# An attention LSTM's recurrence re-laid: scores in four column groups, new orders on three engines

## The edit

Pair p of scores goes to the partitions from 32·(p % 4) on, with a stationary of 8 columns in place of 32, so consecutive score matmuls stand in four different column groups of TensorE; maximum, exponential and transpose then work on 128 partitions, and the first copy after the transpose picks the right columns out. The embedding gates of both halves are one set of matmuls with 64 moving columns, half of the set in each half-step, with gates in banks by the parity of the time step. The attention matmuls run part by part, smallest need first. `keep_warm` is gone. The sums come in five pieces (was four). New orders: TensorE projects before anything else in a half-step; VectorE does the first sum before the copies of alpha, and the last two after the attention's splits; ScalarE does the last tanh after the gates' tanh. The loops hold four half-steps in place of two.

```diff
-        SUMS = ((0, 2), (2, 4), (6, 3), (9, 7))
+        SUMS = ((0, 3), (3, 4), (7, 3), (10, 3), (13, 3))
 ...
-            def gates(h, which, parts):
-                for g in range(4):
+            def gates(tp, which, width, at, parts, some):
+                for g in some:
                     for a, b in PRODUCTS:
-                        nc.tensor.matmul(bank[4 + h][:, g * HB:(g + 1) * HB],
+                        nc.tensor.matmul(bank[4 + tp][:, g * B + at:g * B + at + width],
                                          wx3[:, which, a, g * D:(g + 1) * D], parts(b), start=False,
                                          stop=False, skip_group_check=True)
-            def keep_warm(count):
-                for _ in range(count):
-                    nc.tensor.matmul(bank[7][:, 0:4 * B], b1p[:, :], gsel[:, :, :].rearrange("p g b -> p (g b)"),
-                                     start=True, stop=True, skip_group_check=True)
+            def gates_embedded(t, tp, some):
+                gates(tp, EMB, B, 0, lambda b: e3[:, b, bass.ds(t * B, B)], some)
+            def gates_state(h, tp, some):
+                gates(tp, STA, HB, h * HB, lambda b: st3[:, h, b, :], some)
+            def masked(h):
+                nc.tensor.matmul(bank[2 + h][:, 0:P], own[:, 0:P], own[:, P:2 * P], start=True, stop=False,
+                                 skip_group_check=True)
             def scores(k, h, chunks):
 ...
-                        b = h * HB + 2 * p
-                        last = nc.tensor.matmul(bank[2 + h][0:HB, 0:P], vrow[:, B - 2 - 2 * p:B - 2 - 2 * p + HB],
+                        b, j, i = h * HB + 2 * p, p % 4, p // 4
+                        last = nc.tensor.matmul(bank[2 + h][32 * j:32 * j + 8, 0:P], vrow[:, 6 - 2 * i:14 - 2 * i],
                                                 ex[:, b:b + 2, :].rearrange("p b t -> p (b t)"),
-                                                start=False, stop=p == HB // 2 - 1)
+                                                start=False, stop=i == 3, skip_group_check=True)
 ...
-            def step(k, h, then):
-                gates_state(k, h)
-                turned(k, h)
-                if then is not None:
-                    project(k + 1, 1 - h)
-                    keep_warm(3)
-                    gates_known(k + 1, 1 - h, then)
-                    scores(k + 1, 1 - h, (0,))
-                attention(k, h)
-                if then is not None:
-                    scores(k + 1, 1 - h, (1, 2))
-                gates_attention(k, h)
-                if then is not None:
-                    scores(k + 1, 1 - h, (3,))
+            def step(k, h, t, tp, more=True, later=True):
+                if more:
+                    project(k + 1, 1 - h)
+                pe.wait_ge(s_st, START + 5 * k + 5)
+                pe.wait_ge(s_tz, START + k)
+                gates_state(h, tp, (0, 1))
+                turned(k, h)
+                gates_state(h, tp, (2, 3))
+                if more:
+                    masked(1 - h)
+                if later:
+                    if h == 0:
+                        gates_bias(1 - tp)
+                    gates_embedded(t + 1, 1 - tp, (2 * h, 2 * h + 1))
+                attention(k, h, 2)
+                if more:
+                    scores(k + 1, 1 - h, (0,))
+                attention(k, h, 1)
+                attention(k, h, 0)
+                if more:
+                    scores(k + 1, 1 - h, (1, 2))
+                gates_attention(k, h, tp)
+                if more:
+                    scores(k + 1, 1 - h, (3, 4))
 ...
             def step(k, h, t, tp, more=True):
                 act.wait_ge(s_mx, START + k + 1)
+                nc.scalar.activation(al[:, h, :], bank[2 + h][:, 0:P], ACT.Exp, bias=nmx[:, h:h + 1])\
                     .then_inc(s_al, 1)
                 if more:
-                    tanhs(k + 1, 1 - h)
+                    tanhs(k + 1, 1 - h, range(NC - 1))
                 act.wait_ge(s_z, START + k + 1)
+                nc.scalar.activation(tz[:, h, :, :], z, ACT.Tanh).then_inc(s_tz, 1)
+                if more:
+                    tanhs(k + 1, 1 - h, (NC - 1,))
 ...
+                if more:
                     sums(k + 1, 1 - h, (0,))
+                dve.wait_ge(s_alT, START + k + 1)
 ...
                 if more:
-                    sums(k + 1, 1 - h, (1, 2))
+                    sums(k + 1, 1 - h, (1,))
                 dve.wait_ge(s_asum, START + k + 1)
                 nc.vector.reciprocal(rs[:, h, :], bank[h][:, P:P + HB]).then_inc(s_rs, 1)
                 if more:
-                    sums(k + 1, 1 - h, (3,))
+                    sums(k + 1, 1 - h, (2,))
 ...
                 atc.ended()
+                if more:
+                    sums(k + 1, 1 - h, (3, 4))
```

More of the change, by code:

```diff
@@ L299, in build @@
         Wh = sbr1("Wh", [P, D])
-        vrow = sbr1("vrow", [P, 2 * B - 2])
+        vrow = sbr1("vrow", [P, 14])
         b_att = sbr1("b_att", [P, 1])
@@ L307, in build @@
         gsel = sbr1("gsel", [P, 4, B], BF16)
-        own = sbr1("own", [2, B + P], BF16)
+        own = sbr1("own", [2, 2 * P], BF16)
         ones = sbr1("ones", [P, P], BF16)
@@ L319, in build @@
         unit = sbr1("unit", [P, HB])
-        nmx = sbr1("nmx", [HB, 2])
+        nmx = sbr1("nmx", [P, 2])
         al = sbr1("al", [P, 2, P])
@@ L1253, in project, with gates_bias @@
                 nc.tensor.matmul(bank[h][:, 0:HB], Wh[:, :], state[:, h, :], start=True, stop=True).then_inc(s_hw, 1)
[L1255 to L1262, removed]
+            def gates_bias(tp):
+                nc.tensor.matmul(bank[4 + tp][:, 0:4 * B], b1p[:, :], gsel[:, :, :], start=True, stop=False,
+                                 skip_group_check=True)
[5 more added lines that the diff above has]
+                nc.tensor.matmul(bank[2 + h][:, 0:P], own[:, 0:P], own[:, P:2 * P], start=True, stop=False,
+                                 skip_group_check=True)
             def scores(k, h, chunks):
@@ L1268, in scores @@
                     for p in range(n0, n0 + count):
-                        b = h * HB + 2 * p
-                        last = nc.tensor.matmul(bank[2 + h][0:HB, 0:P], vrow[:, B - 2 - 2 * p:B - 2 - 2 * p + HB],
+                        b, j, i = h * HB + 2 * p, p % 4, p // 4
+                        last = nc.tensor.matmul(bank[2 + h][32 * j:32 * j + 8, 0:P], vrow[:, 6 - 2 * i:14 - 2 * i],
                                                 ex[:, b:b + 2, :].rearrange("p b t -> p (b t)"),
-                                                start=False, stop=p == HB // 2 - 1)
+                                                start=False, stop=i == 3, skip_group_check=True)
                 if NC - 1 in chunks:
                     last.then_inc(s_sc, 1)
-            def gates_state(k, h):
-                pe.wait_ge(s_st, START + 5 * k + 5)
-                gates(h, STA, lambda b: st3[:, h, b, :])
             def turned(k, h):
@@ L1282, in turned, with attention, gates_attention @@
                 nc.tensor.transpose(bank[h][:, 0:P], al[:, h, :], ident[:, :]).then_inc(s_alT, 1)
[L1284 to L1289, removed]
-                out3 = bank[2 + h][:, P:P + 3 * HB].rearrange("p (c b) -> p c b", c=3)
-                for p in range(HB // 2):
[L1292 to L1299, removed]
+            def attention(k, h, part):
+                out3 = bank[2 + h][:, P:P + 3 * HB].rearrange("p (c b) -> p c b", c=3)
+                pe.wait_ge(s_alc, START + 4 * k + (4, 3, 1)[part])
+                if part == 0:
+                    for other in range(3):
+                        last = nc.tensor.matmul(bank[h][:, P:P + HB], ones[:, :], alpha3[:, h, other, :],
+                                                start=other == 0, stop=other == 2)
+                    last.then_inc(s_asum, 1)
+                for p in range(HB // 2):
+                    last = nc.tensor.matmul(
+                        out3[:, 0:3 - part, 2 * p:2 * p + 2], ctx3[:, part, h * HB // 2 + p, :],
+                        alpha3[:, h, 0:3 - part, 2 * p:2 * p + 2], start=part == 2 and p == 0, stop=part == 0,
+                        skip_group_check=True)
+                if part == 0:
+                    last.then_inc(s_attn, 1)
+            def gates_attention(k, h, tp):
                 for b, step in ((0, 2), (1, 5), (2, 6)):
@@ L1304, in gates_attention @@
                         for a in range(3 - b):
-                            last = nc.tensor.matmul(bank[4 + h][:, g * HB:(g + 1) * HB],
+                            at = g * B + h * HB
+                            last = nc.tensor.matmul(bank[4 + tp][:, at:at + HB],
                                                     wx3[:, ATT, a, g * D:(g + 1) * D], at3[:, h, b, :], start=False,
@@ L1308, in gates_attention @@
                 last.then_inc(s_z, 1)
-            def step(k, h, then):
-                gates_state(k, h)
-                turned(k, h)
-                if then is not None:
```

(71 more changed lines are left out.)

## The program it belongs to

```python
f_proj = jnp.einsum('bnf,fa->bna', feats, Wf) + b_att
def step(carry, embed_t):
    h0, c0 = carry
    e = jnp.tanh(f_proj + (h0 @ Wh)[:, None, :])
    scores = jnp.einsum('bna,a->bn', e, v)
    alpha = jax.nn.softmax(scores, axis=-1)
    attn = jnp.einsum('bn,bnf->bf', alpha, feats)
    x = jnp.concatenate([embed_t, attn], axis=1)
    h0n, c0n = _lstm_cell(x, h0, c0, W_ih0, W_hh0, b_ih0, b_hh0)
    h1, c1 = _lstm_cell(h0n, h0n, c0n, W_ih1, W_hh1, b_ih1, b_hh1)
    return ((h0n, c0n), h1)
(_, _), outs = jax.lax.scan(step, (h0, c0), jnp.swapaxes(embeddings, 0, 1))
```

## Baseline

| what | value |
|---|---|
| time, median of 3 (lowest to highest) | 2420.09 us (2416.07 to 2421.11) |
| profiled execution's own time, by its span | 2414.7 us |
| one half-step of the recurrence, steady state | 8.29 us, 128 of them |
| PE busy in the whole span | 1962.7 us (81%) |
| VectorE (DVE) busy in the whole span | 1380.9 us (57%) |
| ScalarE (ACT) busy in the whole span | 868.5 us (36%) |
| score matmuls, L1270, all 128 half-steps | 520.2 us busy, 4096 records (two per fp32 matmul) |
| chain that ended last, share of PE | 73%, of it L1270 21% |

### Profiler output for the unedited kernel

One profiled execution on the slowest core, in us unless ns is written; L12 is line 12 of the kernel. 1 busy time (PEld: TensorE's weight loads), 2 busy tenths in 40 slices (PEclk: granted clock), 3 DMA queues, 4 the chain that ended last, 5 costly groups with the idle time before them and its releaser, 6 DMA issues.

```text
span 2414.7 us, 72822 instructions
## 1 busy us (share of the span) xinstructions
PE 1962.7 (81%) x26508; PEld 1581.8 (66%) x26557; DVE 1380.9 (57%) x4375; ACT 868.5 (36%) x1888; POOL 536.5 (22%) x962
## 2 busy tenths in 40 slices
PE   4499838772799999999999999999459999606990
PEld 1399715541688888888888888887225555306990
DVE  3466664546666666666666666665765666442343
ACT  1211112424333433433343343333433333306880
POOL 0155514050111111111111111111012222045135
PEclk9555569995899999999999999999779999758995
DMA  4000013114000000000000000000000000304113
GB/s 151 16 24 24 19 55 85 39 48 153 1 0 0 0 0 0 0 0 0 0 0 0 0 0 0 0 0 1 0 0 0 0 0 0 87 29 129 54 47 91
DMA packets 72455, 63.62 MB, mean 26 GB/s; under 512 B 13419, under 2 KB 62960, under 8 KB 72162
## 3 DMA queue, kind: packets, MB, share of 16 engines
q1 hardware_dynamic: 66274, 50.59, 6.8%
q0 software_dynamic: 6144, 12.60, 1.8%
HBM read 37.60 MB, written 25.56 MB: 26 GB/s over the span
## 4 chain that ended last, share of the span: by engine, by line
PE 73%; DVE 10%; ACT 5%; issue 5%; POOL 3%; DMA 1%; DVEq 1%; SPq 1%; ACTq 1%; POOLq 0%
PE bank L1270 21%; PE bank L1293 6%; PE bank L1665 5%; PE bank L673 4%; PE bank L1305 4%; PE bank L1240 3%; PE bank L2014 3%; PE bank L2002 3%; PE bank L1704 2%; ACT al L1404 2%; PE bank L699 2%; PE bank L1282 2%; PE bank L1247 2%; DVE nmx L1501 2%; PE bank L1692 1%
## 5 line engine op out<-in xcount | busy, mean ns | idle before, releaser
L1270 PE MATMUL bank<-ctxT,vrow 128*32 128x128 f32 x4096 | 520.2, 275 | 0.1
L1270 PEld LDWEIGHTS bank<-ctxT,vrow 128*32 128x32 f32 x4096 | 417.0, 110 | 16.0 <-ACT ctxT L1400 0.5
L1400 ACT ACTIVATE ctxT<-ctxT 128x256 f32<-128x256 f32 (+3 forms) x512 | 308.7, 626 | 312.3 <-DVE ctxT L1494 312.3
L1494 DVE TENSOR_TENSOR ctxT<-fT,bank 128x256 f32<-128x256 f32 (+3 forms) x512 | 331.5, 668 | 0.8 <-PE bank L1253 0.8
L1613 POOL TENSOR_TENSOR hT<-state,unit 128x32 f32 x128 | 32.2, 251 | 864.3 <-DVE state L1553 864.3
L1293 PE MATMUL bank<-alpha,ctx 128*128 128x6 bf16 (+2 forms) x6144 | 171.4, 164 | 0.0
L1293 PEld LDWEIGHTS bank<-alpha,ctx 128*128 128x128 bf16 x6144 | 162.7, 95 | 0.0
L1665 PE MATMUL bank<-kblk,qst 128*64 128x512 f32 x256 | 129.9, 626 | 7.9 <-issue 7.9
L1931 POOL TENSOR_TENSOR kblk<-kT,headmask 128x1024 f32<-128x1024 f32 x32 | 65.0, 2032 | 298.6 <-PE bank L1665 191.6
L1539 DVE SCALAR_TENSOR_TENSOR ca<-tz,Call 128x32 f32<-128x32 f32 x128 | 24.6, 192 | 180.7 <-ACT tz L1409 180.7
L673 PE MATMUL bank<-hT,kblk 128*128 x512 | 115.1, 419 | 6.2 <-issue 5.3
(11 more groups left out here) (335 smaller groups left out, 3591.6 us busy)
## 6 DMA issues: line engine op xcount, KB each, us to landing
scratch_slots<-land SPq DMA_DIRECT2D x2, 2560.0 KB, 14.9
scratch_outs<-sortT SPq DMA_DIRECT2D x4, 1280.0 KB, 6.1
wexp<-in_wexp SPq DMA_DIRECT2D x1, 4112.0 KB
vraw<-in_ctx SPq DMA_DIRECT2D x64, 64.0 KB, 2.3
wexp<-in_wexp SPq DMA_DIRECT2D x1, 3072.0 KB, 10.9
scratch_slots<-sortd SPq DMA_DIRECT2D x1, 3072.0 KB, 12.6
sortd<-scratch_slots SPq DMA_DIRECT2D x4, 768.0 KB, 8.2
scratch_outs<-sortd SPq DMA_DIRECT2D x4, 768.0 KB, 4.1
```

The costliest lines, as they stand in the source:

```text
L1270: last = nc.tensor.matmul(bank[2 + h][0:HB, 0:P], vrow[:, B - 2 - 2 * p:B - 2 - 2 * p + HB], ex[:, b:b + 2, :].rearrange("p b t -> p (b t) ...
L1400: nc.scalar.activation(e, e, ACT.Tanh).then_inc(s_ex, 1)
L1494: nc.vector.tensor_tensor(ex[:, bs, :], fT[:, bs, :], bank[h][:, 2 * n0:2 * (n0 + count)].unsqueeze(2).to_broadcast([P, 2 * count, S]), AL ...
```

## Forecast, written ahead of the run

TensorE bounds the recurrence before, VectorE's order after: its work and waits make 7.2 to 7.3 us, forecast 7.35 a half-step. Saving 0.94 us times 128, some 120 us, from 2420 gives 2300 us, range 2245 to 2390.

## On the chip

Change in run time: +3.3%.

The changed kernel takes 2497.77 us (median of 4, 2496.91 to 2498.97) against 2420.6 us (median of 4); the ratio on record is 1.0327, interval 1.0311 to 1.0342. The profiled execution's span is 2497.1 us, and its mean granted clock over the whole span 0.655 where it was 0.879. The granted clock is the share of full speed that TensorE is given: 1.00 is 2.4 GHz and 0.50 is 1.2 GHz.

A forecast was written before the change was run, and what follows sets the result against it.

The forecast's parts named there:

- the clock would stay full: TensorE in the recurrence keeps full clock; rival: mostly half clock, about 9 us a half-step, 2510 us, one chance in ten.
- the fillers were 0.3 to 0.5 us to be won: In each half-step, dropping the three fillers takes 0.3 to 0.5 us of work from TensorE.
- column groups overlap two- to threefold: Consecutive score matmuls on TensorE overlap, taking 2.0 to 2.6 us off 3.9; rival: no overlap, about 8.1 us, 2396 in all.
- the embedding gates save about 0.35 us: In each half-step, half of the embedding gates' matmuls go from TensorE, about 0.35 us.
- 7.35 us at full clock, by VectorE's work and four waits: Half-step: VectorE's 5.21 us plus 0.1, waits for projection 0.55, gates' tanh 0.5, last scores 0.3, chains of splits 0.6.
- no longer the bound: TensorE in a half-step needs only about 5.0 to 5.6 us after the change, leaving VectorE's order to set the time.

## Looking back

### Why the prediction was wrong

It forecast 2300 us (2245 to 2390) and a gain; the kernel takes 2497.77 us. The main cause is the clock: through the recurrence TensorE is granted 1.2 GHz (0.50) where the kernel before had 2.4 GHz (1.00), and a mean half-step takes 8.90 us in place of 8.27. With eight wide matmuls of no use (fillers) in each half-step, put only where TensorE waits, the same re-laid kernel kept a clock of 0.99, its mean half-step was 7.78 us, and it took 2356.32 us, 2.6% less than before. The half clock so costs at least (8.90 − 7.78) × 127 = 142 us, and the re-laying at full clock gains (8.27 − 7.78) × 127 = 62 us. "At least", since fillers cost something themselves: with three more of them in each half-step a half-step took 0.14 us longer.

- **That the clock would stay full: wrong, and this is the step that failed.** The forecast named the case, with 9 us per half-step and 2510 us; that was close to the 8.90 and 2497.77 measured, in part by luck, as no working led to the 9 us. But it got one chance in ten. The reason was a busy share, read from slices of other stages with 70 to 80% and a clock of 0.9. The same 40 slices of before held the counterexample: the third and the fourth show TensorE 90% busy or more at a clock of 0.5. Busy share is not a guide here: the changed kernel's TensorE is busy 7.60 of 8.82 us at clock 0.50, the old kernel without fillers 8.00 of 8.18 at 1.00 and 9.55 of 9.64 at 0.82 in the very next half-step. Many matmuls last longer at half clock (twelve embedding gates 0.75 us against 0.46), so the busy share stays high after the fall. The page "TensorE: Matmul & The Clock Gate" of the Trainium skill says, in its part on the clock gate, that the clock is at one of two levels. The trace agrees as far as it shows: around the fall in the first half-step the windows of 1 us are at 1.00 and then at 0.50.
- **What took the clock: the scores in four column groups.** With them alone put back into one group, no filler and all else changed, the clock was 1.00 through the recurrence, and the kernel took 2454.31 us (one run). The four groups do not rule out the full clock: with them kept and TensorE's waits filled it was 0.99. What it is in the shorter scores that lets the clock fall is not shown.
- **That the fillers were 0.3 to 0.5 us to be won: wrong.** In the kernel before, taking the three small ones out alone won 0.1 us in a half-step at full clock (8.18 against 8.29), but made the clock go up and down and cost 3.5% in all (2502.82 us, one run). In the changed kernel the same three put back were not enough: clock 0.50, 2578.82 us.
- **That column groups overlap two- to threefold: right in size, at the lower end.** At full clock a score record takes 55 ns in the chain against 118 before, 2.1 times less. The page "TensorE: Matmul & The Clock Gate" of the Trainium skill, in its part on packing small matmuls, gives 2.38 times for three tiles of 32 columns with 512 moving ones. The 2.1 here, for four groups, fp32, 8 stationary and 128 moving columns, is near that but no test of it. The stationary became narrower with the groups, from 32 to 8 columns, and no run parts the two.
- **That the embedding gates save about 0.35 us: too much.** With 64 moving columns the twelve matmuls take 0.35 to 0.46 us of the chain, and the twenty-four of before 0.59, so 0.1 to 0.25.
- **7.35 us at full clock, by VectorE's work and four waits: 0.4 us too short.** In the kernel with the eight wide fillers VectorE's work is about right (5.4 us of a half-step, 5.3 forecast), and so are three of the waits: 0.50 us for the projection (0.55 forecast), 0.41 for the gates' tanh (0.5) and 0.21 for the last scores (0.3). But the list lacked one: the reciprocal waits 0.82 us for TensorE. The forecast left TensorE some 5.0 to 5.6 us of work (its own terms add up to 4.8 to 5.6) and took "no longer the bound" to mean that it is off the path. Yet the projection, 36 gate matmuls, the transpose, the mask, two parts of the attention and a piece of scores stand in one queue between a new state and the sum that the reciprocal needs, 3.18 us in all at full clock and 4.13 at half. The new orders are no gain by themselves: with the scores in one group the half-step was 8.56 us at clock 1.00, more than 8.27.

What stays open: why the old kernel without fillers loses the clock for parts of its half-steps, with TensorE busy for at least 0.94 us of every microsecond around the fall, while the re-laid one with scores in one group, which is less busy (7.93 of 8.52 us), keeps it.

### What to carry to other kernels

When a change makes TensorE faster in a stage that it fills, price the half clock first and as the likely case if idle time is to appear; matmuls "of no use" may be what the stage's speed stands on. Put such fillers into TensorE's waits and not ahead of work that another engine waits for: three narrow ones (256 columns) ahead of the attention took 0.33 us of the chain even at a clock of 0.99. Look at the clock after each try: eight wide ones (512 columns) in the waits held it (2356.32 us), three narrow ones ahead of the attention left it at 0.50 (2578.82 us), and nine narrow ones, three of them there, let it go up and down (2594.05 us). Number, width and place changed together, so these runs do not tell which of them decides. An engine that is no longer busiest can still hold the path by the order of its queue: follow the queue from the new value to the next wait before calling it free.

### What the runs showed of the hardware that was not expected

- At half clock no group of matmuls looked at here took quite twice as long, and some hardly longer. In the chain of the changed kernel (clock 0.50) sixteen attention matmuls took 0.40 and 0.52 us, and twelve state gates 0.32; in that of the same kernel with eight wide fillers (1.00) it was 0.38, 0.49 and 0.29. What took 1.6 to 1.8 times as long were groups with more moving columns or fp32: six score records 0.54 against 0.33, the transpose 0.29 against 0.16, and twelve embedding gates 0.75 against the 0.46 that they took at full clock with the scores put back into one group (half-steps without the bias matmul).
- In the kernel before without its fillers, one half-step lost 1.42 us in a single row of fourteen fp32 score records (3.14 us in place of 1.72), at half clock, although TensorE had been busy for 7.91 of the 8 us ahead of it.
- A half-step with the same instructions took 8.17 us at clock 0.99 and 10.04 us at 0.50 in one execution.
